# Graph network, linear attention and mixed FFN: the edges' arrays are loaded between the tiles of the first stage, and early y products move from tiles 14 to 44 to tiles 8 to 38

## The chip, the cores and the metric

One Trainium2 chip, one of its cores. The metric is device microseconds of one execution. The times here are of three runs and of one profiled execution. The engines of the core work side by side and synchronise with semaphores: TensorE (PE, matrix products into the PSUM banks), VectorE (DVE), ScalarE (ACT), GpSimd (POOL) and SyncE (SP), which here only issues transfers. Transfers run on 16 DMA engines.

## The reference

6250 nodes with 512 features, 100000 edges sorted by their target `dst`. Cut to what matters:

```python
xn = layernorm(x)
support = segment_sum(edge_weight[:, None] * xn[src], dst)       # 6250 x 512
gnn = support @ gnn_weight + gnn_bias
q, k, v = elu(xn@Wq+bq)+1, elu(xn@Wk+bk)+1, xn@Wv+bv             # 8 heads
mix = (q @ (k^T v) / (q . sum(k))) @ Wp + bp
x = x + gnn + mix
z = layernorm(x)
g = mean(relu(z@gfc1_w.T + gfc1_b) @ gfc2_w.T + gfc2_b)          # 8 gates
W1m, W2m = W1 + sum_e g_e tv_W1[e], W2 + sum_e g_e tv_W2[e]      # biases, norm likewise
out = x + layernorm(z + relu(z@W1m.T + b1m) @ W2m.T + b2m) * lng + lnb
```

## The kernel before

The nodes are 49 tiles of 128 rows. Each engine has one program of its own, written out in order; `block.sync`, `block.scalar` and so on hold them.

**First stage** (0 to about 162 us). It runs in ticks, one tile per tick, and all engines have a function `head_tick` (SP: `head_stores`, L671) that says what they do in tick `at`. For tile `t`: SP loads it into `acc` (`load_x`, L660; tile `at + 8` in tick `at`). DVE takes its statistics (L1473; of four tiles one group ahead: tiles 4q+4 and 4q+5 in tick 4q, 4q+6 and 4q+7 in tick 4q+1) and makes scales (L1489 to L1493) from a square root that ACT takes. ACT writes the normalised tile as float32 (`xnb`) and as its float16 high part (`xhl`, L895), DVE subtracts for the low part (L1506; its count is `head.low`). A tick later PE turns both parts (L2110, eight 128x128 transposes). Two ticks later DVE (even tiles, L1539) or ACT (odd tiles, L923) copies the turned tile to `xtb`, and SP stores both forms to HBM, as `x_rows` (L690) and `xt_rows` (L696). `xhl` and `xtb` have four places each, which are freed by these stores.

For the 16 tiles of `EARLY` (14, 16, ..., 44) the product y = tile times `gnn_weight` is made within the stage: PE in tick t+3 (`y_early`, twelve matmuls from line L2070), ACT's high part (L944) and DVE's remainder (L1562) in tick t+5, then SP's store to `y_rows` (L704). It needs `Wg16`, whose parts are made at the ticks `G_LARGEST_AT`, `G_SCALE_AT`, `G_HIGH_AT` and `G_LOW_AT` from `Wgraw`, a transfer that ACT issues at the start (L858).

The edges' arrays are prepared on the side. SP issues `load_edges` (L610) behind the first eight tiles and the biases and ahead of tick 0: `dst`, `src` and weights as three 98x1024 tiles (`dstL`, `srcL`, `ewL`), the group starts `srow` in one row, and `qfirst`, for each 128 edges the first target of their run. These are 31 transfers. DVE works on them in three functions whose ticks are in the tables `INTEGERS_AT`, `TARGETS_AT` and `TABLES_AT`: `edge_integers` (L1383, relative targets, maxima, integer parts), `edge_targets`, `edge_table`. PE turns the arrays at `SPREAD_AT` and `TURN_AT`, ACT writes tables at `RELS_AT` and `HIGHS_AT`. SP loads `Wk` and `Wq` in eight pieces from tick `KQ_LOADED_AT` on; `KQ_LARGEST_AT`, `KQ_SCALE_AT` and `KQ_BIAS_AT` are DVE's, POOL's and ACT's further work for them, the last being six small transfers `krows` and `qrows` (L935).

**Between the stages.** After its last tick SP waits for these six transfers and for POOL's constants, then loads turned tiles (`xta`, `xtc`, L716) for the 33 late y products. POOL waits for all `x_rows` stores and, since its third buffer of gathered rows lies over `yearly`, for the stores of the 16 early y tiles.

**Second stage** (about 165 to 1200 us). In slots, POOL gathers rows by edge (L1232, 784 transfers: the first 128 from `x_rows`, the others from `y_rows`), PE weighs and adds them (`part`, L2183; `place`), and the late y products, the k products, the q products and the mix stand between. Then follow the gate's stage and the FFN with the output.

## Time and profile before

| | us |
|---|---|
| median of 3 runs | 1540.74 (1538.54 to 1540.74) |
| the profiled execution | 1546.39 |
| its span | 1543.6 |
| PE busy | 1343.7 (87%) |
| DVE busy | 987.1 (64%) |
| ACT busy | 648.5 (42%) |
| POOL busy | 878.8 (57%) |

The span is the time from the first to the last instruction in the one profiled execution. Shares are means over stages that have different limits: over the whole span PE is the busiest engine, but in the first 165 us it works 88.9 us and DVE 133.2. So the change has to be read from windows and timelines of the first stage. In the windows a granted clock of 1.00 is the full speed of TensorE. An instruction's idle time and what ended it stand in square brackets behind it.

### The profile page before, as it was taken

The numbers are of one execution on the slowest core, as the hardware profiler recorded it, in microseconds if no ns is written. First come the engines' busy times: TensorE is split into PE (matmuls) and PEld (weight loads), VectorE is DVE, ScalarE is ACT, GpSimd is POOL, SyncE is SP. The second block draws the span as 40 slices with busy tenths as digits, with TensorE's granted clock in tenths as the row PEclk, the third lists the DMA queues.
The fourth block names the chain that finished last, engine by engine and source line by source line (L and its number), as shares of the span: only waits on it lengthen the run. The fifth ranks groups of instructions, "written<-read, shape, count | busy, mean of one in ns | idle before, by whom it ended". The sixth has DMA issues, their size and how long they took to land. (4 is left out here: it accounts for less than half of the span.)

```text
span 1543.6 us, 25131 instructions
## 1 busy us (share of the span) xinstructions
PE 1343.7 (87%) x8017; PEld 620.0 (40%) x8017; DVE 987.1 (64%) x2024; ACT 648.5 (42%) x1048; POOL 878.8 (57%) x907
## 2 busy tenths in 40 slices
PE   1567799799998999988998999999996799889993
PEld 1433344344443334343444444444443344454441
DVE  6888333344444445536777677888887777256887
ACT  4778232233333233312333344343343466327773
POOL 1003577777777777776777777777773000026663
PEclk9989999899999999988999999999998899899997
DMA  7898999889888888886777777787775979624452
GB/s 221 281 339 306 316 347 371 281 274 305 281 271 272 269 276 272 279 262 179 238 238 237 246 237 239 238 258 244 238 230 144 247 197 230 181 96 141 170 183 88
DMA packets 206304, 375.12 MB, mean 243 GB/s; under 512 B 77628, under 2 KB 83406, under 8 KB 206192
## 3 DMA queue, kind: packets, MB, share of 16 engines
q0 software_dynamic: 62720, 205.57, 43.3%
q1 hardware_dynamic: 142752, 167.08, 33.4%
q8 instruction: 60, 0.98, 0.3%
q10 hardware_dynamic: 720, 1.06, 0.2%
q14 instruction: 52, 0.43, 0.1%
HBM read 296.58 MB, written 65.38 MB: 234 GB/s over the span
## 5 line engine op out<-in xcount | busy, mean ns | idle before, releaser
L1232 POOL DMA_INDIRECT rows<-y_rows,idxT x468 | 451.7, 965 | 152.8 <-issue 139.2
L968 ACT ACTIVATE mb<-bank,ones,ncols 128x512 f32<-128x512 f32 x98 | 76.3, 779 | 384.4 <-PE bank L2070 384.4
L1610 DVE SCALAR_TENSOR_TENSOR acc<-bank,maskt,acc 128x512 f32 x196 | 138.0, 745 | 70.4 <-PE bank L2202 51.9
L2183 PE MATMUL bank<-rows,hots 128*32 128x512 f16 x1740 | 128.1, 401 | 28.1 <-DMA rows<-y_rows,idxT 20.4
L1633 DVE SCALAR_TENSOR_TENSOR kf<-bank,cols,mb 128x512 f32<-128x512 f32 x49 | 36.8, 751 | 175.3 <-ACT mb L971 175.3
L2070 PE MATMUL bank<-ztg,G 128*128 128x512 f16 (+1 forms) x624 | 132.3, 375 | 14.9 <-DMA ztg<-zhigh 14.8
L2070 PE MATMUL bank<-Wk,xta 128*128 128x512 f16 x588 | 139.7, 389 | 0.0
L1232 POOL DMA_INDIRECT rows<-x_rows,idxT x112 | 109.4, 977 | 51.4 <-issue 33.2
L2070 PE MATMUL bank<-Wq,xta 128*128 128x512 f16 x588 | 136.6, 382 | 0.0
L2070 PE MATMUL bank<-KVP,qT 128*128 128x512 f16 x588 | 135.4, 380 | 0.0
L2167 PE MATMUL bank<-xr,kh 128*128 128x512 f16 x392 | 118.7, 385 | 0.0
L571 POOL CAST b<-b2f 1x512 bf16<-1x512 f32 x1 | 0.6, 599 | 182.7 <-DVE b2f L1976 182.7
L2202 PE MATMUL bank<-part,plc 128*128 128x512 f32 x190 | 101.3, 616 | 0.7 <-ACT part L962 0.7
L2110 PE MATMUL bank<-ident,xhl 128*128 128x128 f16 x392 | 38.3, 256 | 70.4 <-DVE xhl L1506 69.5
L2070 PEld LDWEIGHTS bank<-ztg,G 128*128 128x128 f16 x624 | 59.2, 100 | 89.0 <-issue 25.9
L2183 PEld LDWEIGHTS bank<-rows,hots 128*32 128x32 f16 x1740 | 54.0, 144 | 97.6 <-issue 77.4
L1232 POOL DMA_INDIRECT line<-y_rows,idxT x80 | 76.4, 955 | 24.4 <-issue 24.1
L2070 PEld LDWEIGHTS bank<-Wk,xta 128*128 128x128 f16 x588 | 58.7, 100 | 75.1 <-issue 10.0
L2070 PEld LDWEIGHTS bank<-Wq,xta 128*128 128x128 f16 x588 | 57.9, 98 | 76.6 <-issue 13.1
L2070 PEld LDWEIGHTS bank<-KVP,qT 128*128 128x128 f16 x588 | 53.5, 98 | 76.6 <-issue 17.3
L1279 POOL TENSOR_TENSOR acc<-acc,lnbb 128x512 f32 (+1 forms) x49 | 69.5, 1426 | 19.7 <-ACT zq L1109 19.7
L2070 PE MATMUL bank<-xd,W1m 128*128 128x512 f16 (+1 forms) x312 | 70.1, 377 | 6.3 <-DVE W2m L2004 3.9
(328 smaller groups left out, 2496.2 us busy)
## 6 DMA issues: line engine op xcount, KB each, us to landing
xta<-xt_rows SPq DMA_DIRECT2D x115, 256.0 KB, 4.2
x_rows<-xhl SPq DMA_DIRECT2D x49, 256.0 KB, 3.4
xt_rows<-xtb SPq DMA_DIRECT2D x49, 256.0 KB, 3.7
xr<-x_rows SPq DMA_DIRECT2D x49, 256.0 KB
zt_rows<-ztg SPq DMA_DIRECT2D x49, 256.0 KB, 2.3
acc<-in_x SPq DMA_DIRECT2D x48, 256.0 KB, 3.9
xd<-zt_rows SPq DMA_DIRECT2D x12, 1024.0 KB, 5.6
out<-ob SPq DMA_DIRECT2D x48, 256.0 KB, 2.0
```

The costliest lines, as they stand in the source:

```text
L571: link(eng.tensor_copy(dest[:, 0, :], work[:, :]))
L968: nc.scalar.activation(mb[:, :], of[:, :], ACT.Relu, scale=ncols[:, col:col + 1], bias=ones[:, 0:1]).then_inc(f_min, 1)
L1232: pool.indirect_dma_start(out=row_slot(s, k).rearrange("p a d -> p (a d)"), out_offset=None, in_=x_rows if s < XSTEPS else y_rows, in_offs ...
L1279: pool.tensor_tensor(flat(acc, t), flat(acc, t), lnbb[:, :], ALU.add).then_inc(based, 1)
L1610: nc.vector.scalar_tensor_tensor(out=flat(acc, tile + m), in0=edge_bank(n)[:, :], scalar=maskt[:, m, n:n + 1], in1=flat(acc, tile + m), op ...
L1633: nc.vector.scalar_tensor_tensor(out=kf[:, b, :], in0=bank[5][:, :], scalar=cols[:, 1:2], in1=mb[:, :], op0=ALU.mult, op1=ALU.max).then_in ...
L2070: ins = nc.tensor.matmul(dest, lhs, rhs, start=(n == 0 and only), stop=(n == len(pairs) - 1), skip_group_check=not only)
L2110: ins = nc.tensor.transpose(turned16(base + b)[:, part, c, :], rows_[:, c * P:(c + 1) * P], ident16[:, :])
L2167: ins = nc.tensor.matmul(bank[c][:, :], (kh, kl)[p][:, b, s], xr[:, b, q, :], start=isinstance(t, int) and t == 0 and i == 0, stop=isinsta ...
L2183: ins = nc.tensor.matmul(edge_bank(n)[W * k:W * k + W, :], hots[:, r, p, :, hot_column(s, k)], row_slot(s, k)[:, q, :], start=s == FIRST[n ...
L2202: nc.tensor.matmul(edge_bank(n)[:, :], plc[:, n % (3 * WG), :], part32[:, n % 2, :], start=True, stop=True).then_inc(placed, 1)
```

## The change

- The edges' arrays are issued by SP in nine pieces, one in each tick from 1 (`EDGES_AT`) to 9, ahead of the tile load of that tick, instead of all ahead of tick 0: `dst`, `src`, weights, two pieces of group starts, four of `qfirst`. The transfers are the same 31.
- What DVE, PE and ACT do with them comes later: `edge_integers` at ticks 11 to 14 (before 2, 4, 6, 8), `edge_targets` at 15 to 17 (10, 12, 14), `edge_table` at 20, 24, 26 (16, 21, 23), with the turns and ACT's tables accordingly.
- The largest of `Wgraw` comes at tick 4 (1), its scale at 7 (3), `Wg16` at 8 to 10 (5 to 7). ACT issues `Wgraw` when tile 3 is there, not tile 1.
- The early y products are those of tiles 8, 10, ..., 38, the late ones of all others; sixteen and 33 as before.
- The pieces of `Wk` and `Wq` come from tick 27 on (24), their largest at 32 and 36 (29, 34), scales at 38 (36), bias rows at 48 and 49 (46, 47).

```diff
+EDGES_AT = 1
-INTEGERS_AT, TARGETS_AT, TABLES_AT = (2, 4, 6, 8), (10, 12, 14), (16, 21, 23)
-KQ_LOADED_AT, PACKED_AT = 24, 33
-G_LARGEST_AT, G_SCALE_AT, G_HIGH_AT, G_LOW_AT = 1, 3, 5, 6
-KQ_LARGEST_AT, KQ_SCALE_AT, KQ_BIAS_AT = (29, 34), 36, (46, 47)
+INTEGERS_AT, TARGETS_AT, TABLES_AT = (11, 12, 13, 14), (15, 16, 17), (20, 24, 26)
+KQ_LOADED_AT, PACKED_AT = 27, 33
+G_LARGEST_AT, G_SCALE_AT, G_HIGH_AT, G_LOW_AT = 4, 7, 8, 9
+KQ_LARGEST_AT, KQ_SCALE_AT, KQ_BIAS_AT = (32, 36), 38, (48, 49)
...
-EARLY = list(range(14, 46, 2))
+EARLY = list(range(8, 40, 2))
...
             load_biases()
-            load_edges()
+
+            def edge_loads(part):
+
+                if part < 3:
+                    load_edges((dstL, srcL, ewL)[part], (dst, src, edge_weight)[part])
+                elif part < 5:
+                    load_group_starts(((0, 1, 2), (3, 4))[part - 3])
+                elif part < 9:
+                    load_first(((0,), (1, 2), (3,), (4,))[part - 5])
 
             def head_stores(g, j):
                 at = tile_at(g, j)
+                if at >= EDGES_AT:
+                    edge_loads(at - EDGES_AT)
...
-            act.wait_ge(x_loaded[1], 16)
+            act.wait_ge(x_loaded[3], 16)
             act.dma_start(Wgraw[:, :, :], gnn_w.rearrange("(c p) n -> p c n", p=P)).then_inc(w_loaded[0], 16)
```

`load_group_starts` and `load_first` hold the parts of the former `load_edges` that fill `srow` and `qfirst`; their argument names the runs of groups that are loaded.

SP's queue behind the biases. Before, the last edge pieces stand ahead of the first tile load and store of the ticks:

```order
L648 DMA qfirst<-in_dst 35x2x1 x4
L639 DMA qfirst<-in_dst 24x8x1
L642 DMA qfirst<-in_dst 1x6x1
L644 DMA qfirst<-in_dst 1x2x1
L663 DMA acc<-in_x 128x512
L690 DMA x_rows<-xhl 128x1024
L663 DMA acc<-in_x 128x512
L690 DMA x_rows<-xhl 128x1024
```

After, ticks 0 to 2:

```order
L676 DMA acc<-in_x 128x512
L713 DMA x_rows<-xhl 128x1024
L619 DMA dstL<-in_dst 96x1024
L619 DMA dstL<-in_dst 1x1024
L621 DMA dstL<-in_dst 1x672
L624 DMA dstL<-in_dst 1x352x1
L676 DMA acc<-in_x 128x512
L713 DMA x_rows<-xhl 128x1024
L619 DMA srcL<-in_src 96x1024
L619 DMA srcL<-in_src 1x1024
L621 DMA srcL<-in_src 1x672
L676 DMA acc<-in_x 128x512
```

A tile load and a store now stand ahead of the first piece, and each further load stands behind one piece.

DVE at ticks 1 to 3 before (L1331 is the largest of `Wgraw`, L1387 the first work on the edges):

```order
L1506 TENSOR_TENSOR xhl<-xnb,xhl 128x512
L1331 TENSOR_REDUCE mx<-Wgraw 128x1
L1539 COPY xtb<-bank 128x1024
L1506 TENSOR_TENSOR xhl<-xnb,xhl 128x512
L1387 SCALAR_TENSOR_TENSOR relL<-dstL,qfirst 98x1024
L1390 CAST srcL<-srcL 98x1024
L1489 RECIPROCAL rs<-sd_60 128x4
```

and after, ticks 1 to 4:

```order
L1529 TENSOR_TENSOR xhl<-xnb,xhl 128x512
L1562 COPY xtb<-bank 128x1024
L1529 TENSOR_TENSOR xhl<-xnb,xhl 128x512
L1512 RECIPROCAL rs<-sd_60 128x4
L1514 TENSOR_SCALAR rs<-rs 128x4
L1516 SCALAR_TENSOR_TENSOR nb<-var_58,rs 128x4
L1529 TENSOR_TENSOR xhl<-xnb,xhl 128x512
L1496 BN_STATS st_59<-acc 128x6 x2
L1562 COPY xtb<-bank 128x1024
L1529 TENSOR_TENSOR xhl<-xnb,xhl 128x512
L1354 TENSOR_REDUCE mx<-Wgraw 128x1
```

Between the low parts of tiles 1 and 3 nothing foreign stands any more.

ACT at the last ticks of the stage before, from tick 46 on:

```order
L895 ACTIVATE xhl<-acc,nb,rs 128x512
L935 DMA krows<-b_139 1x16x32 x3
L883 ACTIVATE sd_60<-var_58,epsc 128x1
L895 ACTIVATE xnb<-acc,nb,rs 128x512
L895 ACTIVATE xhl<-acc,nb,rs 128x512
L923 COPY xtb<-bank 128x1024
L935 DMA qrows<-b_139 1x16x32 x3
L944 ACTIVATE yearly<-bank,cols 128x512
L895 ACTIVATE xnb<-acc,nb,rs 128x512
L895 ACTIVATE xhl<-acc,nb,rs 128x512
L923 COPY xtb<-bank 128x1024
L944 ACTIVATE yearly<-bank,cols 128x512
```

and after:

```order
L918 ACTIVATE xhl<-acc,nb,rs 128x512
L946 COPY xtb<-bank 128x1024
L918 ACTIVATE xnb<-acc,nb,rs 128x512
L918 ACTIVATE xhl<-acc,nb,rs 128x512
L958 DMA krows<-b_139 1x16x32 x3
L946 COPY xtb<-bank 128x1024
L958 DMA qrows<-b_139 1x16x32 x3
L967 ACTIVATE ylate<-bank,cols 128x512 x9
```

The bias rows are now the last thing that ACT issues in the stage, and no `yearly` is left there.

## Rows read from the trace of the kernel before

**Rows 1.** Windows of the first stage: stretch, length, busy us clock, DMA share, GB/s.
```profile
8.40:23.20 14.80, 2.61 (x22) 2.12 (x23) 7.85 (x14) 7.05 (x10) 0.38 (x1) 1.00 0.63 167
...
48.00:90.00 42.00, 29.17 (x190) 18.69 (x191) 36.73 (x90) 36.94 (x48) 0.00 (x0) 0.96 0.83 281
90.00:124.00 34.00, 24.99 (x168) 13.39 (x167) 27.02 (x54) 24.41 (x35) 0.00 (x0) 0.85 0.99 362
```

**Rows 2.** Waits of PE, 165 to 700 us: who, for whom, total, times, longest.
```profile
PE bank L2183 <- DMA rows<-y_rows,idxT: 11.5, 10, 3.4
```

**Rows 3.** Timeline of SP, 8 to 28 us: start, us, line, transfer, count.
```profile
8.39 0.65 SPq L617 DMA_DIRECT2D dstL<-in_dst  x2
...
18.39 2.47 SPq L648 DMA_DIRECT2D qfirst<-in_dst  x7
...
23.24 0.40 SPq L663 DMA_DIRECT2D acc<-in_x  x1
...
26.64 1.09 SPq L663 DMA_DIRECT2D acc<-in_x  x1
```

**Rows 4.** Groups of DVE, 0 to 162 us: busy us, mean ns, idle before.
```profile
L1473 DVE BATCH_NORM_STATS2 st<-acc 128x6 f32<-128x512 f32 x49 | 31.8, 682 | 10.5 <-DMA acc<-in_x 6.8 <-issue 2.5 <-DVE idxT L1451 0.6
...
L1562 DVE SCALAR_TENSOR_TENSOR yearly<-bank,cols,yearly 128x512 f16<-128x512 f32 x16 | 12.1, 756 | 3.5 <-ACT yearly L944 3.3
...
L1331 DVE TENSOR_REDUCE mx<-Wgraw 128x1 f32<-128x2048 f32 x1 | 2.3, 2285 | 3.6 <-DMA Wgraw<-in_L_gnn_weight 3.6
...
L1387 DVE SCALAR_TENSOR_TENSOR relL<-dstL,qfirst 98x1024 f32<-98x1024 int32 x1 | 1.2, 1225 | 1.7 <-DMA qfirst<-in_dst 1.7
...
L1408 DVE CAST srowf<-srow 1x392 f32<-1x392 int32 x1 | 0.4, 351 | 0.0
```

**Rows 5.** Transfers on the page: count, KB each, median us from issue to landing.
```profile
x_rows<-xhl SPq DMA_DIRECT2D x49, 256.0 KB, 3.4
...
acc<-in_x SPq DMA_DIRECT2D x48, 256.0 KB, 3.9
```

**Rows 6.** Timeline of all engines, 14 to 46 us.
```profile
14.81 0.66 DVE L1506 TENSOR_TENSOR xhl<-xnb,xhl 128x512 f16<-128x512 f32 x1
...
22.63 1.03 PE L2110 MATMUL bank<-ident,xhl 128*128 128x128 f16 x8 [6.07 <-DVE xhl L1506]
...
45.95 1.27 DVE L1473 BATCH_NORM_STATS2 st<-acc 128x6 f32<-128x512 f32 x2
```

**Rows 7.** DMA of 8.4 to 23.2 us.
```profile
DMA packets 2679, 2.47 MB, mean 167 GB/s; under 512 B 1767, under 2 KB 1767, under 8 KB 2679
```

**Rows 8.** Timeline of DVE, 157 to 160 us.
```profile
157.93 0.69 DVE L1506 TENSOR_TENSOR xhl<-xnb,xhl 128x512 f16<-128x512 f32 x1
159.52 0.75 DVE L1562 SCALAR_TENSOR_TENSOR yearly<-bank,cols,yearly 128x512 f16<-128x512 f32 x1 [0.90 <-ACT yearly L944]
```

**Rows 9.** Timeline of SP, 158 to 163 us.
```profile
158.65 0.32 SPq L690 DMA_DIRECT2D x_rows<-xhl  x1
...
161.00 0.47 SPq L704 DMA_DIRECT2D y_rows<-yearly  x1
...
162.09 1.49 SPq L716 DMA_DIRECT2D xta<-xt_rows  x2
```

**Rows 10.** Timeline of all engines, 164 to 167 us.
```profile
164.81 1.30 POOL L1232 DMA_INDIRECT rows<-x_rows,idxT  x1 [15.87 <-DMA y_rows<-yearly]
...
166.40 7.25 PE L2070 MATMUL bank<-Wg,xta 128*128 128x512 f16 x24 [7.10 <-DMA xta<-xt_rows]
```

**Rows 11.** Timeline of ACT, 150 to 153 us.
```profile
150.86 0.61 ACTq L935 DMA_DIRECT2D krows<-b  x1
...
152.61 0.80 ACT L895 ACTIVATE xhl<-acc,nb,rs 128x512 f16<-128x512 f32 x1
```

**Rows 12.** Timeline of PE: two early y products.
```profile
100.38 2.75 PE L2070 MATMUL bank<-Wg,xtb 128*128 128x512 f16 x12
...
110.58 5.28 PE L2070 MATMUL bank<-Wg,xtb 128*128 128x512 f16 x12
```

More of the change, by code:

```diff
@@ L608, in pack_edges, with load_edges @@
                                  pad[:, :, 0:NG * EG - E]).then_inc(edges_packed, 16)
-            def load_edges():
+            last_dst = dst.rearrange("(a n b) -> a n b", a=1, b=1)[:, E - 1:E, :]
+            real = -(-E // P)
+            def load_edges(dest, source):
                 per = EC * P
-                last_dst = dst.rearrange("(a n b) -> a n b", a=1, b=1)[:, E - 1:E, :]
                 sp.wait_ge(chain, 2)
-                for dest, source in ((dstL, dst), (srcL, src), (ewL, edge_weight)):
-                    for lo, hi in ((0, 96), (96, ERAW)):
-                        sp.dma_start(dest[lo:hi, :], source[lo * per:hi * per].rearrange("(p w) -> p w", w=per)
-                                     ).then_inc(edges_loaded, 16)
-                    sp.dma_start(dest[ERAW:EP, 0:EREST], source[ERAW * per:E].rearrange("(a n) -> a n", a=1)
-                                 ).then_inc(edges_loaded, 16)
-                sp.dma_start(dstL[ERAW:EP, EREST:per].rearrange("p (n b) -> p n b", b=1), last_dst.broadcast_to([1, EPAD, 1])).then_inc(edges_loaded, 16)
-                real = -(-E // P)
+                for lo, hi in ((0, 96), (96, ERAW)):
+                    sp.dma_start(dest[lo:hi, :], source[lo * per:hi * per].rearrange("(p w) -> p w", w=per)
+                                 ).then_inc(edges_loaded, 16)
+                sp.dma_start(dest[ERAW:EP, 0:EREST], source[ERAW * per:E].rearrange("(a n) -> a n", a=1)
+                             ).then_inc(edges_loaded, 16)
+                if source is dst:
+                    sp.dma_start(dstL[ERAW:EP, EREST:per].rearrange("p (n b) -> p n b", b=1),
+                                 last_dst.broadcast_to([1, EPAD, 1])).then_inc(edges_loaded, 16)
@@ L623, in load_edges, with load_group_starts @@
+            def load_group_starts(runs):
                 at, col = 0, 0
-                for m, slots in RUNS:
+                for r, (m, slots) in enumerate(RUNS):
                     n = K4 * slots // m
                     have = min(n, (real - at) // m)
-                    sp.dma_start(srow[:, col:col + have], flat_dst[:, at * P:min(E, (at + have * m) * P):m * P]
-                                 ).then_inc(edges_loaded, 16)
+                    if r in runs:
+                        sp.dma_start(srow[:, col:col + have], flat_dst[:, at * P:min(E, (at + have * m) * P):m * P]
+                                     ).then_inc(edges_loaded, 16)
@@ L629, in load_edges @@
                     at, col = at + n * m, col + n
-                rest = K4 * NGP - have - (col - n)
-                sp.dma_start(srow[:, col - rest:col].rearrange("p (n b) -> p n b", b=1),
-                             last_dst.broadcast_to([1, rest, 1])).then_inc(edges_loaded, 16)
+                if len(RUNS) - 1 in runs:
+                    rest = K4 * NGP - have - (col - n)
+                    sp.dma_start(srow[:, col - rest:col].rearrange("p (n b) -> p n b", b=1),
+                                 last_dst.broadcast_to([1, rest, 1])).then_inc(edges_loaded, 16)
@@ L634, in load_edges, with load_first @@
+            def load_first(runs):
                 at = 0
-                for m, slots in RUNS:
+                for r, (m, slots) in enumerate(RUNS):
+                    if r not in runs:
+                        at += K4 * slots
+                        continue
                     end = at + K4 * slots
```

4 lines of the change are left out of this document (2 added, 2 removed).

## The prediction

> **What bounds the kernel now.** I read the waits of PE first, then windows over the first stage, then the timelines of SP and DVE at its two ends. From 165 us on PE is the engine to follow: it works, or it waits for gathers of POOL, 11.5 us for those of `y_rows` alone [rows 2]. That part of the program is not touched, so what the change is worth is the time at which it can begin. It begins with the first gather at 164.81 us and PE's first late y product at 166.40 us [rows 10]. Before them lies the first stage: 49 tiles are loaded, normalised, turned and stored, one tile per tick of a hand-written order.
>
> Inside the first stage the limits follow each other. From 8.4 to 23.2 us SP issues the edges' 31 transfers and nothing else (its next tile load stands at 23.24) [rows 3]; DVE is busy 7.85 of 14.80 us and the DMA engines 0.63 of the time [rows 1]. DVE is late there twice: 3.6 us before the largest of `Wgraw`, and 1.7 us before `relL`, which waits for the last edge piece `qfirst` [rows 4]. After that DVE is nearly full. From 90 to 124 us the DMA engines are the limit, share 0.99 at 362 GB/s, with DVE busy 27.02 of 34.00 us [rows 1].
>
> I compare the two kernels at X, the moment at which DVE starts the low part of the last tile (48): 157.93 us before [rows 8].
>
> **Term A: ticks 0 to 10, -2.5 us.** The two waits of DVE go, 3.6 + 1.7 = 5.3 us [rows 4]: `relL` comes at tick 11 and the largest of `Wgraw` at tick 4. The eleven edge instructions from line 1387 to line 1408 (1.2 us the first, 0.4 us the last [rows 4], some 7.0 us all together with the gaps behind them) are not removed, they are due at ticks 11 to 14 instead of 2 to 8. So DVE would reach the statistics of tiles 14 and 15 (tick 9), which it started at 45.95 us [rows 6], at 45.95 - 5.3 - 7.0 = 33.7 us. What is late next is tile 15 itself, since SP has to issue the pieces between the tiles. I count its queue up to the load of tile 15 in tick 7. Eight loads, seven `x_rows` and five `xt_rows` at about 0.45 us: 9.0 us. The pieces of ticks 1 to 7: all pieces are 23.24 - 8.39 = 14.85 us, less the seven transfers of ticks 8 and 9 (four at 2.47 / 7 = 0.35 and three that take 2.2 together), so 11.2 us [rows 3]. And waiting: SP can't store tile 1 before its low part ends at 14.81 + 0.66 = 15.47 us [rows 6], and has issued by then 8.4 + 3 x 0.45 + 1.7 = 11.45, so 4.0 us. Sum 8.4 + 9.0 + 11.2 + 4.0 = 32.6 us; the tile lands 3.9 us later [rows 5], at 36.5 us, and DVE waits for it 2.8 us. Removed 5.3, new wait 2.8: -2.5 us. Bounds: the new wait costs nothing (-5.3), or it eats the whole gain (0). Behind the wait stand the low part of tile 9 and the second half of `Wg16`, for which PE's first early product waits with about a tick of room.
>
> The pieces themselves: 1767 of the 2679 packets between 8.4 and 23.2 us are under 512 B [rows 7]. The engines are busy 0.63 x 14.8 = 9.3 us there, and the 2.47 MB would take 6.8 us at 362 GB/s, so the small packets are worth 2.5 us of engine time. I cost them at nothing beyond term A, because the DMA engines have room beside DVE's pace in ticks 1 to 10; without that room they cost up to those 2.5 us. The Trainium skill (DMA: Bandwidth & Descriptors, Queues, rings and completion order) says that each DMA engine takes the descriptors of a queue in the order of its ring. By that rule tiles 12 to 17 land behind the one-element pieces issued ahead of them, and A would be 0 instead of -2.5. No row here shows a tile behind such a piece.
>
> **Term B: sixteen early y products six ticks earlier, -0.8 us to X.** PE's product, ACT's part and DVE's remainder of a y stay the same; the last two stand at ticks 13 to 43 instead of 19 to 49. Ticks 45 and 47 lose a remainder of 0.75 us and a wait for ACT of some 0.8 us each (0.90 at tick 49) [rows 8], 3.1 us. Three are added at ticks 13, 15 and 17, where DVE is full: 3 x 0.756 = 2.3 us [rows 4]. Net -0.8. Bounds: -3.1 (hidden where they arrive) and +1.7 (each also brings its wait for ACT).
>
> **Term C: the stretch in which the DMA engines are the limit, -2 us.** The eight pieces of `Wk` and `Wq` come three ticks later, the same bytes. DMA idled (1 - 0.63) x 14.8 = 5.5 us between 8.4 and 23.2 us [rows 1]; part of this is now used. When the stretch is reached, three more y tiles (0.79 MB, 2.2 us at 362 GB/s) are stored already. Bounds 0 and -5.5; I take -2, near the y tiles' share, because DVE and not DMA paces the ticks in between.
>
> X moves by -2.5 - 0.8 - 2.0 = **-5.3 us**.
>
> **Term D: from X to the next stage.** DVE's remainder at 159.52 us stands ahead of the last copy of `xtb` and waits 0.90 us [rows 8]; it goes, -0.9. SP's store of the last early y at 161.00 us [rows 9] goes from in front of the last `xt_rows`: -0.5. Against this stands a new wait. The bias rows `krows` and `qrows` are now issued by ACT at ticks 48 and 49 instead of 46 and 47, and SP waits for all six ahead of its `xta` loads. ACT's queue ran ahead of its program: the first issue came at 150.86 us, 1.75 us before the activation that stands ahead of it (152.61 us), and one takes 0.61 us [rows 11]. Put at the last activations of tile 48, the sixth is issued some 0.2 us after X, and if it takes as long to land as an `x_rows` store (3.4 us) [rows 5], it is there 3.6 us after X. SP would be ready 162.09 - 157.93 - 1.4 = 2.8 us after X [rows 8, 9]. So 0.8 us are lost again, bounds 0 and 2.5 (no running ahead). PE's first late y product moves by -5.3 - 1.4 + 0.8 = **-5.9 us**.
>
> The gathers waited for the last early y to land (164.81 us) [rows 10]. Now they wait for the last `x_rows`: issued at 158.65 us, 3.4 us to land, 162.05 us [rows 5, 9]. They move by -5.3 - 2.8 = **-8.1 us**. PE waits for gathers later [rows 2], so part of that lead counts. I take 7 us, the middle of 5.9 and 8.1.
>
> The profiled execution took 1546.39 us around a span of 1543.6 us; it becomes 1539.4. The median of the runs is 1540.74 us, 5.65 us below the profiled one; the forecast for it is 1540.74 - 7.0 = **1533.7 us**. Its own range, one of A to D at a bound at a time, is 1530 to 1537.6 us.
>
> **Rivals.**
> *The front gain is given back (no change, 1539 us).* DVE waits for tile 15 as long as it waited before (A = 0), and the DMA stretch is no shorter (C = 0); left are B and half of D, about -1.5 us. For it: the count of SP's queue is tight, and DMA is full anyway from 90 us on [rows 1]. Against it: DMA idled 5.5 us before and need not now.
>
> *PE's clock binds in ticks 11 to 26 (no change, 1541 us).* An early product took 2.75 us at 100.38 us, but 5.28 us at 110.58 us [rows 12]: 12 x 512 columns in that time are 2.2 and 1.2 per ns, the higher and the lower of the array's two levels (2.4 and 1.2 GHz; the granted clock of 90 to 124 us is 0.85 in the mean [rows 1]). The turn of a tile took 1.03 us early on [rows 6]. Eight slow products and sixteen such turns are 58.7 us, to which the turns of the edges' arrays come. DVE needed 42 us for 14 ticks in 48 to 90 us [rows 1]; for 16 ticks with the deferred 7.0 us that is about 55 us. With the edges' turns PE is some 7 us over it, which eats the gain. Against it: products ran fast before with similar idle times. The Trainium skill (TensorE: Matmul & The Clock Gate, Part 1: The HAM clock gate) states that the array's clock follows how busy PE has been. By that rule this rival needs PE idle enough between products, which the longer ticks of DVE would give.
>
> *A bigger gain (1529 us).* A is -5.3, C is -4 and the gathers' lead counts in full, -12 us. For it: DVE idles 10.5 us before statistics, 6.8 of it for `in_x` [rows 4], some of which may go too. Against it: SP's queue in term A.
>
> *Slower: SP's issues take twice as long (1546 us).* With the DMA queues full an issue took 1.09 us instead of 0.40 (26.64 us against 23.24 us) [rows 3]. If the twenty tile transfers of ticks 0 to 7 take 0.9 us each, tile 15 comes 9 us later, DVE waits 11.8 us instead of 2.8, and A is +6.5; with -0.8 from B, nothing from C and -0.6 from D that is +5.1 us. It decides from about 0.9 us per issue on. For it: the queues are fuller from 8 us on, since tiles, stores and pieces come together. Against it: at DVE's pace DMA has room there.
>
> **How the numbers follow.** Forecast 0.54, gain given back 0.19, PE's clock 0.06, bigger gain 0.11, slower 0.10. A measurement of this kernel can't tell 0.2% (3.1 us) from no change, so "faster" is below 1537.7 us and "slower" above 1543.8 us. Faster: 0.54 + 0.11 = 0.65; same 0.19 + 0.06 = 0.25; slower 0.10. The range reaches from the bigger gain into the no-change cases, 1529 to 1541.5 us.
>
> **What would show it.** A: no wait of DVE before `relL`; instead one before the statistics of tile 14 or 15; and a DMA share well over 0.63 from 8.4 to 23.2 us. C: the stretch with a DMA share of 0.99 starts later in ticks and is shorter. D: the first gather comes well ahead of the first late product, and SP is held by `qrows`. In numbers, X near 152.6 us, first gather near 156.7 us, first late product near 160.5 us. I am wrong if X moves by less than 3 us, or if X moves and the gathers end no earlier.

## The result and the profile after

| | before | after |
|---|---|---|
| median of 20 runs each, us | 1542.68 (1537.15 to 1549.66) | 1538.63 (1528.18 to 1543.74) |
| the profiled execution, its span | 1546.39, 1543.6 | 1537.19, 1535.4 |
| X (low part of tile 48 on DVE) | 157.93 | 155.86 |
| first gather of POOL | 164.81 | 160.71 |
| PE's first late y product | 166.40 | 163.49 |

The changed kernel is faster: ratio 0.9968, interval 0.9955 to 0.9982, about 4.9 us (2.8 to 6.9), or 4.1 us by the two medians (the three runs of before that the forecast started from had 1540.74 us, so 1538.63 stands against a forecast of 1533.7). Forecast were 7 us, 1529 to 1541.5. Single executions of one kernel lie up to 16 us apart, so one profile's end says little about 4 us; what follows is read from starts inside the first stage, and checked over several kernels.

The windows of the first stage after the change, to be read beside [rows 1] (columns: stretch, length, busy us of PE, weight loads, DVE, ACT and POOL, granted clock, DMA share, GB/s):

```profile
8.40:23.20 14.80, 4.09 (x32) 3.09 (x32) 9.37 (x24) 9.94 (x14) 0.00 (x0) 1.00 0.84 273
23.20:48.00 24.80, 12.78 (x79) 7.78 (x80) 21.94 (x50) 17.86 (x24) 0.38 (x1) 1.00 0.89 283
48.00:90.00 42.00, 30.56 (x197) 17.28 (x194) 34.26 (x89) 32.78 (x42) 0.38 (x1) 0.84 0.78 266
90.00:124.00 34.00, 24.16 (x159) 12.83 (x160) 30.82 (x61) 27.47 (x40) 0.00 (x0) 0.90 0.93 330
```

The idle DMA time of the front is used: share 0.84 instead of 0.63 from 8.4 to 23.2 us, and 0.93 instead of 0.99 from 90 to 124 us, where DVE is now busy 30.8 us instead of 27.0. Of the packets of 8.4 to 23.2 us a quarter is small, where [rows 7] had two thirds:

```profile
DMA packets 2282, 4.04 MB, mean 273 GB/s; under 512 B 551, under 2 KB 551, under 8 KB 2282
```

The share of 0.84 is a mean of unlike parts. From 15 to 18 us it is

```profile
15.00:18.00 3.00, 2.48 (x23) 1.93 (x20) 2.43 (x7) 2.64 (x4) 0.00 (x0) 1.00 0.49 128
...
DMA packets 444, 0.38 MB, mean 128 GB/s; under 512 B 295, under 2 KB 295, under 8 KB 444
```

so half of the DMA time is idle there, while two tile loads are on their way, and two of three packets are small. This comes back under term A.

SP's loads of tiles 8, 9 and 15 stand between the pieces; compare [rows 3]:

```profile
8.62 0.36 SPq L676 DMA_DIRECT2D acc<-in_x  x1
...
13.57 0.60 SPq L676 DMA_DIRECT2D acc<-in_x  x1
...
33.84 0.35 SPq L676 DMA_DIRECT2D acc<-in_x  x1
```

and on DVE the statistics of tiles 9 and 15 wait for them (the wait in brackets); the third row is the low part of tile 10, which started at 48.79 us before:

```profile
21.30 0.69 DVE L1496 BATCH_NORM_STATS2 st<-acc 128x6 f32<-128x512 f32 x1 [3.80 <-DMA acc<-in_x]
...
37.03 0.69 DVE L1496 BATCH_NORM_STATS2 st<-acc 128x6 f32<-128x512 f32 x1 [1.35 <-DMA acc<-in_x]
...
40.50 0.68 DVE L1529 TENSOR_TENSOR xhl<-xnb,xhl 128x512 f16<-128x512 f32 x1
```

DVE makes the low part of `Wg16` in two halves. Before the change both stand ahead of the statistics of tiles 14 and 15 (45.95 us) and of tile 10's low part,

```profile
38.54 1.26 DVE L1338 SCALAR_TENSOR_TENSOR Wg<-Wgraw,sc,Wg 128x1024 f16<-128x1024 f32 x1
...
40.85 1.28 DVE L1338 SCALAR_TENSOR_TENSOR Wg<-Wgraw,sc,Wg 128x1024 f16<-128x1024 f32 x1
```

and after it both stand behind these statistics, and the second half behind tile 10's low part:

```profile
38.70 1.28 DVE L1361 SCALAR_TENSOR_TENSOR Wg<-Wgraw,sc,Wg 128x1024 f16<-128x1024 f32 x1
...
41.10 1.28 DVE L1361 SCALAR_TENSOR_TENSOR Wg<-Wgraw,sc,Wg 128x1024 f16<-128x1024 f32 x1
```

DVE's groups from 0 to 162 us, in answer to [rows 4]. The waits for `Wgraw` and `qfirst` are gone, those for tiles went from 6.8 to 8.8 us, and the remainders of y wait 6.0 us for ACT instead of 3.3:

```profile
L1496 DVE BATCH_NORM_STATS2 st<-acc 128x6 f32<-128x512 f32 x49 | 32.2, 684 | 10.1 <-DMA acc<-in_x 8.8 <-DVE mx L1354 0.5 <-DVE idxT L1474 0.2
...
L1585 DVE SCALAR_TENSOR_TENSOR yearly<-bank,cols,yearly 128x512 f16<-128x512 f32 x16 | 11.9, 746 | 6.3 <-ACT yearly L967 6.0 <-DVE maskt L1464 0.2
```

Most of that wait is one place. ACT's table of edge weights (`HIGHS_AT`, now 23) stands ahead of a high part of y; before, it stood at tick 20, in which no early y is taken over, and the longest wait of DVE behind it was 1.35 us, at 80.90 us:

```profile
84.50 3.75 ACT L900 ACTIVATE whT<-bank,sc 128x392 f16<-128x392 f32 x2
...
87.74 0.94 ACT L967 ACTIVATE yearly<-bank,cols 128x512 f16<-128x512 f32 x1
...
88.71 0.75 DVE L1585 SCALAR_TENSOR_TENSOR yearly<-bank,cols,yearly 128x512 f16<-128x512 f32 x1 [4.28 <-ACT yearly L967]
```

The end of the stage, all engines, in answer to [rows 8 to 11]:

```profile
155.86 0.69 DVE L1529 TENSOR_TENSOR xhl<-xnb,xhl 128x512 f16<-128x512 f32 x1 [0.94 <-ACT xhl L918]
...
155.97 2.58 ACTq L958 DMA_DIRECT2D qrows<-b  x3
156.58 0.32 SPq L713 DMA_DIRECT2D x_rows<-xhl  x1
...
157.68 0.69 DVE L1562 COPY xtb<-bank 128x1024 f16<-128x1024 f16 x1 [1.13 <-PE bank L2133]
...
160.57 0.80 SPq L739 DMA_DIRECT2D xta<-xt_rows  x2
160.71 1.30 POOL L1255 DMA_INDIRECT rows<-x_rows,idxT  x1 [7.25 <-DMA x_rows<-xhl]
```

The first gather waits for the last `x_rows`, no longer for the last early y, and comes 2.8 us ahead of PE's first late product (1.6 us before).

### The profile page after: what moved, and what is told of

It is laid out like the page before. It is cut to its first block and busy times, and to the rows that moved or that the text cites. A ratio compares the mean times of both kernels' runs of the same rounds, so it can differ in the third digit from the quotient of the medians.

```text
span 1535.4 us, 25131 instructions
## 1 busy us (share of the span) xinstructions
PE 1347.0 (88%) x8017; PEld 621.5 (40%) x8017; DVE 988.5 (64%) x2024; ACT 649.9 (42%) x1048; POOL 879.5 (57%) x907
## 3 DMA queue, kind: packets, MB, share of 16 engines
q0 software_dynamic: 62720, 205.57, 42.7%
## 5 line engine op out<-in xcount | busy, mean ns | idle before, releaser
L2206 PE MATMUL bank<-rows,hots 128*32 128x512 f16 x1740 | 128.1, 401 | 26.9 <-DMA rows<-y_rows,idxT 17.2
L2190 PE MATMUL bank<-xr,kl 128*128 128x512 f16 x196 | 75.6, 386 | 0.0
```

The costliest lines, as they stand in the source:

```text
L2190: ins = nc.tensor.matmul(bank[c][:, :], (kh, kl)[p][:, b, s], xr[:, b, q, :], start=isinstance(t, int) and t == 0 and i == 0, stop=isinsta ...
L2206: ins = nc.tensor.matmul(edge_bank(n)[W * k:W * k + W, :], hots[:, r, p, :, hot_column(s, k)], row_slot(s, k)[:, q, :], start=s == FIRST[n ...
```

## The experiments

Each kernel of an experiment ran beside the kernel before, 12 timed executions each (six of e6 and of e8, 11 of e13). The table gathers their profiles, one of each kernel: DVE's start of the low part of tiles 10, 41 and 48 (X), then first gather, PE's first late product, and the ratio to the kernel before with its interval.

| kernel | tile 10 | tile 41 | X | gather | PE | median, us | ratio |
|---|---|---|---|---|---|---|---|
| before | 48.79 | 142.37 | 157.93 | 164.81 | 166.40 | | 1 |
| changed | 40.50 | 142.47 | 155.86 | 160.71 | 163.49 | 1538.63 | 0.9968 [0.9955, 0.9982] |
| e1_old_early | 39.47 | 138.32 | 152.85 | 160.25 | 160.88 | 1538.67 | 0.9975 [0.996, 0.999] |
| e2_early_only | 49.05 | 143.34 | 158.14 | 162.69 | 165.26 | 1539.81 | 0.999 [0.997, 1.001] |
| e3_block_load | 45.08 | 147.34 | 160.78 | 165.68 | 168.33 | 1543.79 | 1.0015 [0.9996, 1.0034] |
| e5_highs_22 | 41.38 | 142.93 | 155.75 | 160.66 | 163.25 | 1538.7 | 0.9983 [0.9965, 1.0001] |
| e6_early_12 | 39.86 | 140.78 | 155.84 | 161.09 | 162.82 | 1538.81 | 0.9953 [0.9939, 0.9968] |
| e7_wgraw_late | 40.90 | 142.10 | 155.76 | 160.13 | 163.44 | 1539.85 | 0.9971 [0.9955, 0.9987] |
| e8_early_12_bias_46 | 40.02 | 140.01 | 155.57 | 159.79 | 162.35 | 1538.61 | 0.9954 [0.994, 0.9969] |
| e9_all_three | 40.78 | 140.21 | 157.70 | 161.81 | 164.79 | 1541.5 | 0.9976 [0.9959, 0.9993] |
| e10_early_10_14 | 40.47 | 141.49 | 158.87 | 163.07 | 165.50 | 1536.52 | 0.9962 [0.9944, 0.998] |
| e11_early_17 | 40.84 | 141.07 | 156.65 | 160.69 | 163.34 | 1535.9 | 0.9964 [0.9946, 0.9982] |
| e12_early_18 | 41.38 | 143.19 | 158.75 | 162.90 | 165.30 | 1538.94 | 0.9971 [0.9955, 0.9987] |
| e13_bias_by_sp | 40.57 | 141.48 | 156.02 | 162.03 | 164.51 | 1540.34 | 0.9978 [0.9962, 0.9994] |

The kernel before had medians of 1542.89, 1544.97 and 1543.87 us beside runs e1 to e5, e6 to e9 and e10 to e13.

**The change without the earlier y products.**

```diff
-EARLY = list(range(8, 40, 2))
+EARLY = list(range(14, 46, 2))
```

> The changed kernel with the early y products back at tiles 14 to 44; the pieces and all later ticks stay. Theory 'parts add up': the front gain stays (low part of tile 10 at about 40.5 us, as in the changed kernel), fewer remainders stand in ticks 13 to 17, but the last three come back at ticks 45, 47 and 49. The start of the last tile's low part (X) at 154 to 156 us, the first gather 6.9 us behind X again (161 to 163 us), time 0 to 2 us above the changed kernel. Rival 'the end is everything' (the gain is only that the last ticks and the gathers are free of early y): X back at about 158 us, first gather at about 165 us, time as before the change (+4 us). Rival 'the front is everything': time equal to the changed kernel.

```profile
152.85 0.69 DVE L1529 TENSOR_TENSOR xhl<-xnb,xhl 128x512 f16<-128x512 f32 x1
...
157.25 1.39 SPq L739 DMA_DIRECT2D xta<-xt_rows  x2
160.25 1.30 POOL L1255 DMA_INDIRECT rows<-x_rows,idxT  x1 [10.95 <-DMA y_rows<-yearly]
```

X comes 3.0 us earlier than in the changed kernel, 5.1 us earlier than before; the gather, tied to the last early y, comes at nearly the same time, and so do the times. X and the gather are both earlier than expected, and the time, equal to the changed kernel's, can't tell the theory from the rival that the front is everything; X at 152.85 us refutes the other rival, which had it back at 158. The waits of DVE between the low parts of tiles 10 and 41, of this kernel,

```profile
DVE yearly L1585 <- ACT yearly L967: 4.3, 1, 4.3
DVE st L1496 <- DMA acc<-in_x: 1.1, 1, 1.1
```

and of the changed one,

```profile
DVE yearly L1585 <- ACT yearly L967: 6.0, 3, 4.3
DVE st L1496 <- DMA acc<-in_x: 0.7, 1, 0.7
```

show what three more remainders bring there: 3 x 0.746 = 2.2 us of work and 1.7 us of waits for ACT.

**The earlier y products alone.** The kernel before with

```diff
-EARLY = list(range(14, 46, 2))
+EARLY = list(range(8, 40, 2))
```

> The kernel before with only the early y products moved to tiles 8 to 38; edge loads as one block, edge work and weights at the old ticks. Theory 'parts add up': the front is as before (low part of tile 10 at 48 to 49 us), X between 155 and 159 us, gathers start 4 to 5 us behind X instead of 6.9, so first gather at 160 to 163 us and time 1 to 3 us below the kernel before. Rival 'the end is everything': time as the changed kernel (-4 to -5 us). Rival 'the front is everything': time as before (within 1 us).

X stays (+0.2 us), the gather comes 2.1 us earlier, the time is that of before within the interval, which also holds the 1 to 3 us that the theory expected. From tile 10 to X this part costs nothing (109.09 against 109.14 us) where ticks 13 to 17 hold little edge work, and 2.0 us (115.36 against 113.38 in the first run) where the other part has put the edge work there: the two parts of the change collide. These are single profiles: the three other kernels with tiles 8 to 38 and the late edge work take 114.37, 114.86 and 115.70 us, so the cost is 1.0 to 2.3 us.

**The pieces in one block, the late edge work kept.**

```diff
             load_biases()
+            for part in range(9):
+                edge_loads(part)
...
-                if at >= EDGES_AT:
-                    edge_loads(at - EDGES_AT)
```

> The changed kernel with the nine pieces issued in one block ahead of tick 0, as before the change; the edge work stays late. It tells whether the pieces between the tiles matter beside the late work. Theory 'parts add up': SP reaches the first tile load of the ticks only at about 23 us, so DVE waits for tile 8 at tick 4 until about 27 us (before the change it did other work in this time); the low part of tile 10 comes 2 to 5 us later than 40.5, X 1 to 4 us later than 155.9, time 1 to 4 us above the changed kernel. Rival 'only the lateness of the edge work counts': low part of tile 10 at about 40.5 us and time equal to the changed kernel.

SP's first tile load of the ticks stands at 23.87 us again, and DVE reaches it long before:

```profile
26.88 0.69 DVE L1497 BATCH_NORM_STATS2 st<-acc 128x6 f32<-128x512 f32 x1 [10.78 <-DMA acc<-in_x]
```

X is 2.9 us later than before, 4.9 us later than in the changed kernel (1 to 4 were expected), and the time is not better than before; its interval lies wholly above the changed kernel's. Doing the edge work late brings nothing if tile 8 still stands behind the edges' transfers; in the kernel before, work of DVE filled a part of that time.

**ACT's table in a tick without a y.**

```diff
-RELS_AT, HIGHS_AT = 20, 23
+RELS_AT, HIGHS_AT = 20, 22
```

> The changed kernel with ACT's table of high weights at tick 22 instead of 23, so that it is not in a tick that also has an early y. Theory 'ACT collision': in the changed kernel DVE waited 4.28 us at 88.7 us for the y part that stands behind this 3.75 us table on ACT; that wait goes (under 1 us), the low part of tile 27 comes 2 to 4 us before 100.3 us, X 1 to 3 us before 155.9, time 1 to 3 us below the changed kernel. Rival 'DMA takes it back' (the weights' stretch follows anyway): the wait goes but X stays within 1 us and so does the time.

From 60 to 100 us DVE's waits for the high part of y are 1.1 us instead of 5.0, and in their place stands

```profile
DVE rs L1512 <- ACT sd L906: 3.2, 1, 3.2
```

X is the same, as the rival has it; its reason, the DMA engines, isn't needed: the wait has moved within the same ticks. The 3.75 us of ACT go into DVE's path either way; which instruction waits for them only changes its name.

**Early y products of tiles 12 to 42.**

```diff
-EARLY = list(range(8, 40, 2))
+EARLY = list(range(12, 44, 2))
```

> The changed kernel with the early y products of tiles 12 to 42 (EARLY = range(12, 44, 2)), two ticks of that edit instead of six; the last early y is stored from tick 47, two ticks ahead of the last tile. Numbers to stand beside: with tiles 8 to 38 X (DVE starts the low part of tile 48) was 155.86 us and the first gather 160.71; with tiles 14 to 44 X was 152.85 and the first gather 160.25, tied to the last early y. Theory (the early y products cost 3 us at X when their remainders meet DVE's edge work in ticks 13 to 24, and give it back by freeing POOL from the last early y): two remainders instead of three fewer in that stretch, so X near 153.5 to 154.5 us, and the first gather at X + 4.9, near 159 us; the time 1 to 2 us below the changed kernel's 1538.6. Rival (the gathers' lead doesn't count; PE's start, X + 7.6, does): the time follows X, 1 to 2 us below as well, but then the kernel with tiles 14 to 44 (PE's start 160.88 us, 1538.7 us) should have been ahead of this one. Second rival (DVE's pace isn't what sets X): X stays near 155.9 and the time at 1538.6.

Tile 10 to tile 41 takes 100.9 us (98.85 with tiles 14 to 44, 101.97 with 8 to 38), between the two, but tile 41 to X takes 15.06 us instead of 13.39, so X and the time are those of the changed kernel: the theory's 153.5 to 154.5 us and its 1 to 2 us of time did not come, the second rival's numbers did. The front's gain is lost in the last ticks; 1.1 us of it is one low part, which took 1.78 us beside an instruction of POOL.

**`Wgraw` later.** ACT issues it within tick 1.

```diff
-            act.wait_ge(x_loaded[3], 16)
-            act.dma_start(Wgraw[:, :, :], ...).then_inc(w_loaded[0], 16)
...
+                if at == 1:
+                    act.dma_start(Wgraw[:, :, :], ...).then_inc(w_loaded[0], 16)
```

> The changed kernel with the 1 MB load of Wgraw issued by ACT in tick 1 (about 12.5 us) instead of at 6.62 us, ahead of the first tile. In the changed kernel DVE waits 3.80 us at 21.30 us for tile 9, issued at 13.57 us. Theory (tile 9 is late because Wgraw's megabyte shares the DMA engines with it from 6.6 to about 16 us, share near full): the wait for tile 9 becomes under 2 us, and the largest of Wgraw, which stands at 23.09 us, comes without a wait of more than 1 us; X 1.5 to 3 us earlier (153 to 154.4), the time 1 to 3 us less. Rival (the same bytes must pass before tick 9 anyway, so the wait only moves): DVE waits as long in the sum of the first 42 us (8.8 us for tiles), partly for Wgraw or tile 11, X within 0.7 us of 155.86 and the time within 1 us of 1538.6.

```profile
8.87 0.44 ACTq L947 DMA_DIRECT2D Wgraw<-in_L_gnn_weight  x1
...
21.70 0.69 DVE L1496 BATCH_NORM_STATS2 st<-acc 128x6 f32<-128x512 f32 x1 [5.57 <-DMA acc<-in_x]
```

It was issued 2.2 us later, not 6 (ACT's queue ran ahead of its program). A tile waits 5.6 us instead of 3.8, the waits for tiles up to 42 us are 8.8 instead of 8.1 us, X is the same: the rival's numbers held, but for the time, which is 1.2 us above 1538.6. Its reason did not. The DMA engines are no fuller here while tile 9 is on its way: from 15 to 18 us their share is 0.49 again, at 95 GB/s, with 251 of 354 packets under 512 B. A clean separation by 6 us was not reached.

**Tiles 12 to 42 and the bias rows two ticks earlier.**

```diff
-KQ_LARGEST_AT, KQ_SCALE_AT, KQ_BIAS_AT = (32, 36), 38, (48, 49)
+KQ_LARGEST_AT, KQ_SCALE_AT, KQ_BIAS_AT = (32, 36), 38, (46, 47)
```

> The kernel with early y products of tiles 12 to 42 and besides KQ_BIAS_AT = (46, 47) as in the kernel before, so that the six small transfers of krows and qrows are issued two ticks earlier. In the changed kernel SP waited 1.0 us for qrows ahead of the first xta. Theory: that wait goes, and SP's xta and PE's first late y product come 0.8 to 1.0 us earlier relative to X (SP at X + 3.7 instead of X + 4.7); the time moves by at most that. Rival: SP then waits as long for something else (the last xt_rows, or POOL's constants), and PE's start relative to X stays at 7.6 us.

```profile
155.57 0.69 DVE L1529 TENSOR_TENSOR xhl<-xnb,xhl 128x512 f16<-128x512 f32 x1
...
158.54 1.00 SPq L739 DMA_DIRECT2D xta<-xt_rows  x2
```

SP's `xta` comes at X + 3.0 us (X + 4.7 in the changed kernel, X + 3.7 with tiles 12 to 42 alone) and PE starts at X + 6.8 (7.6, 7.0). SP's wait for `qrows`, 1.0 us in the changed kernel and 0.8 with tiles 12 to 42 alone, is gone: the wait of term D is real. The time doesn't show it.

**All three.**

> The three edits together: early y products of tiles 12 to 42, KQ_BIAS_AT = (46, 47), and Wgraw issued in tick 1. Theory: the gains at X and behind it add, X near 151.5 to 152.5 us, PE's first late y product near 158.5 to 159.5, first gather near 156.5 to 157.5, the time 3 to 5 us below the changed kernel's 1538.6 us. Rival (the stretch from 90 us on is limited by the DMA engines and takes back what is gained at the front, as the changed kernel's lead over the one before of 8.3 us at tile 10's low part shrank to nothing when the edge work came): X not below 153.5 us and the time within 1.5 us of the best of the other three.

X is the worst of the four. Tile 41 is reached as early as in the kernel above (140.21 us), and then 17.5 us pass instead of 15.6:

```profile
152.88 2.59 ACTq L958 DMA_DIRECT2D qrows<-b  x3
...
155.57 0.69 ACT L967 ACTIVATE yearly<-bank,cols 128x512 f16<-128x512 f32 x1 [1.69 <-issue]
...
156.29 0.75 DVE L1585 SCALAR_TENSOR_TENSOR yearly<-bank,cols,yearly 128x512 f16<-128x512 f32 x1 [2.62 <-ACT yearly L967]
```

ACT's own issues of `qrows` held it for 2.6 us, the high part of y behind them was late, and DVE waited. Neither theory nor rival had this: of the 1.9 us, 1.0 is in DVE's waits (1.7 more for high parts of y, 0.7 less for tiles), and 0.9 in a low part that took 1.58 us beside an instruction of POOL (see the last section); the DMA stretch has no part in it. The kernel above has the same issues at the same ticks and loses less, so how long they hold ACT differs from one execution to the next.

**Tiles 10, 14, 16, ..., 42.**

```diff
-EARLY = list(range(8, 40, 2))
+EARLY = [10] + list(range(14, 44, 2))
```

> Sixteen early y products of tiles 10, 14, 16, ..., 42, with KQ_BIAS_AT = (46, 47); so one remainder, not two, is added to DVE's edge-laden ticks 13 to 18 compared with tiles 14 to 44, and the last y still ends at tick 47. Numbers beside it, from DVE's low part of tile 10 to that of tile 41: 98.85 us with tiles 14 to 44, 99.99 and 100.92 with tiles 12 to 42, 101.97 with tiles 8 to 38; from tile 41 to X: 14.53, 15.56 (15.06), 13.39. Theory (each early y product that is moved ahead of tick 19 costs about 1 us there, and the last ticks are paced by ACT, whose high parts of y and normalising stand in one queue, so that taking a y out of them gives back only about 0.6 us): tile 10 to tile 41 takes 99.9 us, X near 154.5 to 155.5, the gathers free of the last y, the time within 1.5 us of 1538.6. Rival (the front costs nothing and X scatters by a microsecond or more from one execution to the next): tile 10 to 41 anywhere from 98.5 to 102.

Tile 10 to 41 takes 101.0 us instead of the 99.9 expected, a miss of a microsecond, and X comes 3 to 4 us later than expected; tile 41 to X 17.4 us, again with a high part of y behind `qrows` (DVE waits 1.85 us at 157.47 us). X is the latest of all kernels but one, and the median is among the lowest: X in one execution does not set the time to better than some 3 us.

**Seventeen and eighteen early y products**, `range(10, 44, 2)` and `range(8, 44, 2)`, with `KQ_BIAS_AT = (46, 47)`.

> Seventeen early y products (tiles 10, 12, ..., 42) instead of sixteen, so 32 late ones instead of 33, with KQ_BIAS_AT = (46, 47). Theory (PE sets the pace behind the first stage and has idle time in it): one product of 2.6 to 2.8 us of PE goes out of the second stage, against about 1 us more at X: the time 1.5 us less than with tiles 12 to 42 (1538.6), near 1537. Rival (the late y products fill time in which PE waits for gathers anyway, 11.5 us for y_rows in the kernel before): PE waits those 2.7 us longer for rows, and the time is 0 to 1 us above 1538.6.

> Eighteen early y products (tiles 8, 10, ..., 42), 31 late ones, KQ_BIAS_AT = (46, 47): the last one's step doubled. Theory (PE's pace behind the stage counts): X 2 to 2.5 us later than with sixteen, two products (5.4 us) less of PE behind it, the time about 3 us below 1538.6. Rival (late products hide in the wait for gathers): PE waits for rows 5 us longer and the time is 1 to 2.5 us above 1538.6.

X grows by 1.1 and 3.2 us against sixteen, more than expected for eighteen. PE's waits for gathers from 165 to 700 us, of seventeen,

```profile
PE bank L2206 <- DMA rows<-y_rows,idxT: 17.5, 11, 3.8
PE bank L2206 <- DMA rows<-x_rows,idxT: 6.5, 4, 3.6
PE bank L2206 <- DMA rows_p<-y_rows,idxT: 2.9, 3, 1.6
```

are 26.9 us, and 27.5 us of eighteen, against 21.4 us with sixteen (tiles 12 to 42, bias rows at 46). That is the direction of the rival, but 5.5 us for one product of 2.75 us is more than it has, and the same three waits sum to 16.2 to 28.4 us over the twelve kernels with sixteen. So it is not shown that the saved work is turned into waiting. The median of seventeen is the lowest of all (1535.9 us), that of eighteen is no lower than sixteen's; their ratios, 0.9964 and 0.9971, can't be told from 0.9954 or from the changed kernel's 0.9968. Inconclusive on the time.

**The bias rows by SP.** Tiles 12 to 42; the three issues for `krows` and for `qrows` go from ACT's ticks 46 and 47 to the end of SP's.

```diff
+                if at in KQ_BIAS_AT:
+                    r = KQ_BIAS_AT.index(at)
+                    sp.wait_ge(bias_split, r + 1)
+                    for part in range(3):
+                        sp.dma_start((krows, qrows)[r][part:part + 1, :], b16[:, r, part, :]).then_inc(bias_spread, 16)
```

> Early y products of tiles 12 to 42 and KQ_BIAS_AT = (46, 47), and the six small transfers of krows and qrows are issued by SP at the end of these ticks instead of by ACT. With ACT issuing them at ticks 48 and 49 its queue was held from 153.72 to 158.55 us (4.65 us for six) and ACT normalises tiles 45 to 48 in one stretch without a pause; in one execution with ticks 46 and 47 DVE waited 2.62 us at 156.29 us for a high part of y that stood behind three such issues. Theory (the issues hold ACT, and ACT paces the last ticks): tile 41 to X takes 1 to 2 us less than the 15.1 to 15.6 us with ACT issuing, 13.5 to 14.5; X near 154 us; the time 1 us less at most. Rival (SP is held instead, and the stores of x_rows and xt_rows come later): tile 41 to X unchanged or shorter, but SP's xta not before X + 4 us, and the time the same or up to 1 us more.

```profile
156.02 0.69 DVE L1529 TENSOR_TENSOR xhl<-xnb,xhl 128x512 f16<-128x512 f32 x1
...
156.94 1.77 SPq L728 DMA_DIRECT2D qrows<-b  x3
...
160.94 1.17 SPq L744 DMA_DIRECT2D xta<-xt_rows  x2
162.03 1.30 POOL L1255 DMA_INDIRECT rows<-x_rows,idxT  x1 [9.57 <-DMA x_rows<-xhl]
```

Tile 41 to X takes 14.5 us, at the upper end of the theory's 13.5 to 14.5 and below all kernels with ACT's issues at ticks 46 and 47 and a last y at 47 (15.6, 17.5, 17.4, 15.6, 15.6); X, expected near 154 us, is 156.02, since tile 41 comes late. But the last `x_rows` stands behind SP's three issues, the gather comes at X + 6.0 us instead of X + 4.2, `xta` at X + 4.9, and the time is no better. Both were right: ACT is freed, and SP pays.

## Why the prediction was right, and where its sizes were off

The forecast was faster by 7 us; 4 to 5 us came. The way and the range were right, the parts only in part. X moved by 2.1 us where I had written that I am wrong if it moves by less than 3; so by its own sign the account of the first stage failed. Half of the 4.1 us at the first gather came behind X, by term D. And 1538.63 us is also the number of the rival that gives the front's gain back (1539), above my own bound of 1537.7 for "faster"; only against the later 1542.68 us of the kernel before does it stand clear of no change. Step by step:

**Term A, predicted -2.5 us, measured about -0.1.** Tile 10's low part starts 8.3 us earlier. Of these, 7.0 us are deferred edge work, and 1.2 us are the second half of `Wg16`'s low part (40.85 to 42.04 us before), which has moved behind it. So 0.1 us is gained. In the eight other kernels whose first ten ticks are the same it starts at 39.47 to 41.38 us, which makes A -1.1 to +0.8, and -0.1 in the mean of the nine. DVE's waits say the same: up to tile 10's low part it waited 8.3 us before (3.6 + 1.7 + 3.0 for tiles) and 8.1 after.

The step that failed is in my sum: it left out `Wg16`. Both halves, 2.4 us, go behind the statistics of tiles 14 and 15, so DVE would be ready at 45.95 - 5.3 - 7.0 - 2.4 = 31.3 us, not 33.7, and would wait 5.2 us for a tile that lands at 36.5; then A is -0.1. The count of SP's queue itself was good: tile 15's load was put at 32.6 us and stands at 33.84, landed after 3.2 us instead of 3.9, and its statistics start at 37.03 us, 9.5 us earlier than before (46.55, the second of the two at 45.95 [rows 6]), of which 9.4 are deferred work. Only the place of the wait was wrong: DVE waited 1.35 us for tile 15, and 3.80 us earlier, for tile 9, which was issued at 13.57 us and landed only at 21.2.

Why tile 9 is late is not settled by an experiment, but the rows point at small packets and not at full engines. It stands right behind the piece that fills the end of `dstL`, 352 single elements in one row, issued at 12.88 us. While it is on its way the DMA share falls to 0.49 (15 to 18 us), with 295 of 444 packets under 512 B. The first run (0.45), the run with `Wgraw` later (0.49) and the runs with tiles 12 to 42 and bias rows at 46 (0.52) and with tiles 10, 14 to 42 (0.55) have the same dip. Tile 15 stands behind seven one-element pieces too, issued from 29.43 and 32.44 us on, but these are short, and it took 3.2 us, where the median of the tiles from 23.2 to 48 us is 3.3 us.

I had set a rule against this term. The Trainium skill (DMA: Bandwidth & Descriptors, Queues, rings and completion order) has each DMA engine take descriptors in ring order. By it the elements of that piece would hold those parts of tile 9 that stand behind them on the same engine, and the rows fit this; they don't show which engine a packet ran on. Of the tiles 12 to 17, where I had put its price, tile 15 shows none. I had costed the small packets at nothing, because the DMA engines have room; they have it, and the tile is late all the same. The run that would decide, this one piece moved away from tile 9, was not made.

**Term C, predicted -2 us, measured -2.9, with other parts.** The kernel without the y change takes 98.85 us from tile 10 to tile 41; before it took 93.58, and 7.0 of edge work and 1.2 of `Wg16` are added: -2.9. The waits of DVE there show how it came. The kernel before has

```profile
DVE st L1473 <- DMA acc<-in_x: 3.8, 2, 1.9
DVE st L1473 <- issue: 2.5, 2, 1.3
```

and the changed one 0.7 us for tiles. So 5.6 us of idle time before statistics went, near the bound of -5.5 that I had given, and one new wait of 4.3 us, for the high part behind ACT's table, took much of it. The table's move from tick 20 to 23 was in the diff and not in my sum; the run with tick 22 shows that the cause is not the tick's parity but 3.75 us of ACT while ACT's and DVE's work alternate.

**Term B, predicted -0.8 us, measured +2.0: the other step that failed.** X is 3.0 us later than without the y change. Its first half, three remainders added where DVE is full, was put at +2.3 and is +3.1 (101.97 against 98.85 us, with 101.20 to 102.26 in the three other kernels with tiles 8 to 38): 2.2 of work and 1.7 of waits for ACT, less about 0.8 that other waits gave back. The upper bound had this. Its second half, "Ticks 45 and 47 lose a remainder of 0.75 us and a wait for ACT of some 0.8 us each", 3.1 us, is 1.1 (13.39 against 14.53 us). A wait for ACT is not lost with the remainder if ACT is what sets the pace: in the changed kernel ACT works without a gap of more than 0.5 us from 143.25 to 156 us, and DVE waits for the next tile instead (0.94 us at 155.86). Only ACT's own 0.6 us for each high part goes, 1.2 us. The rest, 3.0 - (3.1 - 1.1) = 1.0 us, lies ahead of tile 10, before the first early y, and is scatter between executions. The second run shows the dependence: without the deferred edge work the same move costs nothing between tile 10 and X.

The parts at X are A -0.1, C -2.9, B +2.0 and -1.0 in the last ticks (14.53 us in the first run against 15.56), which no term had. In these ticks ACT no longer issues the bias rows; that this is the cause was not tested alone. X moved by -2.1 us (forecast -5.3). Without term B the forecast would be -4.5, and the kernel without it has -5.1.

**Term D, right in kind.** The store and the remainder between X and the next stage are gone; SP waits 1.0 us for `qrows` where 0.8 was forecast; PE's start relative to X moved by -0.84 us (forecast -0.6), the first gather's by -2.0 (forecast -2.8). Of the last, 0.7 us are in the landing of the last `x_rows`: the gather comes 4.1 us after its issue at 156.58 us, not 3.4. This is the part that pays for term B: with tiles 14 to 44 the gather waits until X + 7.4 us for the last early y, with tiles 8 to 38 until X + 4.9.

**What of the lead counts.** I had taken 7 between 5.9 (PE's start) and 8.1 (first gather). Measured are 2.9 and 4.1 us, and the time moved by 4.1 to 4.9. Over the twelve kernels with sixteen early products the ratio goes with the first gather (correlation 0.77, 1.15 us of time for 1 us of the gather), less with X (0.56). Most of this rests on two of them, the kernel before and the one with the pieces in one block; over the ten others it is 0.31 for the gather and 0.10 for X. For it stands one pair: the kernel with X at 152.85 us is no faster than the one with 155.86, whose gather comes at the same time. That the time follows the gather is thus plausible and not shown. My own range for the forecast, 1530 to 1537.6 us, doesn't come out either: with one term at a bound the sum reaches 1536.2 us at most.

**The rivals.** *The gain given back* was half right: its first condition, A = 0, came true, its second, C = 0, did not (-2.9), and its 1.5 us lie below the interval of 2.8 to 6.9. My 7 us lie just above it. *PE's clock*: its condition was met, ticks 11 to 26 took DVE 54.6 us (I had put 55) instead of 42.7. The granted clock was 0.84 instead of 0.96 from 48 to 90 us and 0.79 instead of 0.95 from 124 to 157, and higher from 90 to 124 (0.90 instead of 0.85); where it is below 1.00 PE was for a part of the time at the 1.2 GHz level. DVE itself waited for a bank of PE 1.1 and 0.1 us. ACT waited for PE's turns 6.4 us from 48 to 162 us, where it was 4.3 before. How much of that reached DVE through ACT no run tells, but the 7 us that this rival adds to the 55 did not come. The Trainium skill (TensorE: Matmul & The Clock Gate, Part 1: The HAM clock gate) ties the clock to how busy PE has been. These rows don't bear on that clearly: from 48 to 90 us PE was busy for 30.56 us at 0.84 and for 29.17 us at 0.96, and the same work counts as more busy time at the lower clock. *Bigger gain*: no. *Slower by SP's issues*: tile loads of the first ticks took 0.35 to 0.60 us to issue, not 0.9.

## What to carry to other kernels

List all work that a change moves past the point at which two kernels are compared, not only the work that the change is about: 2.4 us of `Wg16` were left out here, and a gain of 2.5 us was forecast where there was none. A wait may be booked as a gain only if the engine waited for is not itself the pace there; look at its gaps first. A move that costs nothing alone can cost two microseconds together with another, when both put work into the same ticks: read their sum per tick, not per part. Loads spread between the tiles of a pipeline gain what the DMA engines idle before; but read the DMA share in short windows, since a mean of 0.84 hid three microseconds at 0.49.
